# Grouping tokens by context expert ahead of the first stage of a two-stage MoE kernel

## The edit

The token ids are sorted first: VectorE counts the tokens of each ctx expert, three small matmuls give each token its place, and eight indirect stores write the rows with their token number, mean and variance to a DRAM table in that order. The tiles are read back from it. Eight tiles with one expert each and three extra ones (a second expert at a border within a tile) form 11 items, run as six unrolled pairs with weight columns chosen by a register. Norms of the ctx stage and of stage 2 are partly made by ScalarE. The top-k and the slots are worked out for groups of 3, 2, 2 and 1 tiles. The operands of the base FFN stay in SBUF, so its tiles no longer pass through DRAM. Only nine chunks more than the base ones (12 in all) are split early with ScalarE's help; GpSimd splits the other 15 alone. All eight zero pads are issued by SyncE. The output goes out by indirect stores of GpSimd to each token's own row.

```diff
-    EARLY = 5
+    EARLY = 3
+    PAIRS = [(-1, -2), (-3, 0), (1, 2), (3, 4), (5, 6), (7,)]
+    GROUPS = [(0, 3), (3, 5), (5, 7), (7, 8)]
+    by_ctx = nc.dram_tensor("by_ctx", [N, XR], F32)
...
 # sync
+            sp.wait_ge(o_rows, 2)
+            sp.wait_ge(st_ctx, 16 * NT)
+            for b in range(NX):
+                row = sp.value_load(tab_tr[0:1, b:b + 1], min_val=0, max_val=(NT - 1) * P)
+                sp.dma_start(xe[:, b, :], by_ctx[ds(row, P), :]).then_inc(ld_xe, 16)
+            for half in range(2):
+                t = slice(half * NT // 2, (half + 1) * NT // 2)
+                sp.dma_start(xres[:, t, :], by_ctx[t.start * P:t.stop * P, :].rearrange("(t p) r -> p t r", p=P),
+                             ).then_inc(ld_main, 16)
...
-            for i in range(NT):
-                sp.wait_ge(mixed, i + 1)
-                sp.wait_ge(f_add, i + 1)
-                sp.dma_start(rows_out[:, i, :], xres[:, i, :]).then_inc(st_out, 16)
...
 # gpsimd
+            for i in range(NT):
+                pool.wait_ge(o_stat, i + 1)
+                g.indirect_dma_start(out=by_ctx[:, :], in_=xa[:, i, :], in_offset=None,
+                                     out_offset=bass.IndirectOffsetOnAxis(ap=slot_ctx[:, i:i + 1].bitcast(U32), axis=0),
+                                     ).then_inc(st_ctx, 16)
...
+            for i in range(NT):
+                pool.wait_ge(mixed, i + 1)
+                pool.wait_ge(f_add, i + 1)
+                g.indirect_dma_start(out=flat_out, in_=xres[:, i, 0:D], in_offset=None,
+                                     out_offset=bass.IndirectOffsetOnAxis(ap=xres[:, i, AT_ID:AT_ID + 1].bitcast(U32), axis=0),
+                                     ).then_inc(st_out, 16)
...
 # vector, the ctx stage
+            for q in range(2, NP):
+                a_low(q - 1)
+                gated(q)
+                if q + 1 < NP:
+                    x_low(q + 1)
+                add_y(q - 1)
+                if q >= 3:
+                    norm_low(q - 2)
+                statistics2(q - 1)
...
 # tensor
-            def up(i):
-                pe.wait_ge(a_xh, i + 1)
-                for half in range(2):
-                    c = slice(half * HALF, (half + 1) * HALF)
-                    product(ps_up[:, c], lambda k: cols((xT_hi, xT_lo), k),
-                            lambda k: (c_hi[:, k, c], c_lo[:, k, c]), KC, a_xl, i + 1).then_inc(a_up, 1)
+            def ctx_col(i):
+                if i < 0:
+                    return C_AT - i * D
+                e = pe.value_load(tab_e[0:1, i:i + 1], min_val=0, max_val=EA - 1)
+                return pe.snap(e * D + C_AT)
+            def up(q):
+                pe.wait_ge(a_xh, q + 1)
+                for s, i in enumerate(PAIRS[q]):
+                    col = at_cols[i] = ctx_col(i)
+                    last = product(ps_up[:, s * D:(s + 1) * D], lambda k: cols((xT_hi, xT_lo), s * D + k * P),
+                                   lambda k: (w_hi[:, ds(col + k * FA, D)], w_lo[:, ds(col + k * FA, D)]), KC, a_xl, q + 1)
+                last.then_inc(a_up, 1)
+            for q in range(NP):
+                up(q)
+                if q + 1 < NP:
+                    x_turn(q + 1)
+                if q >= 4:
+                    logits(q - 3)
+                if q > 0:
+                    down(q - 1)
+                if q >= 3:
+                    norm_turn(q - 2)
+                a_turn(q)
```

More of the change, by code:

```diff
@@ L115, in xattn_moe_ffn @@
[L115 to L124, removed]
+        bn2 = bn1
+        mv2 = sb("mv2", [P, NT, 2])
+        veps2 = sb("veps2", [P, NT])
+        rstd2 = sb("rstd2", [P, NT])
@@ L280, in _ @@
[L280 to L283, removed]
+                sp.dma_start(raw_slot(h), chunk_src(h)).then_inc(ld_raw[h], 16)
+            load_chunk(0)
+            load_chunk(1)
+            sp.wait_ge(k_zero, 1)
+            sp.dma_start(xs[DUMMY * P:(DUMMY + 1) * P, :], zeros[:, :]).then_inc(st_dummy, 16)
+            sp.wait_ge(o_rows, 2)
+            sp.wait_ge(st_ctx, 16 * NT)
@@ new lines, in _ @@
+            for b in range(NX):
[5 more added lines that the diff above has]
+                             ).then_inc(ld_main, 16)
+            for h in range(2, RAW):
+                load_chunk(h)
@@ L284, in _ @@
+            sp.dma_start(ys[RT_LEAST * P:RT_TILES * P, :].rearrange("(t p) d -> p t d", p=P),
+                         zeros[:, :].unsqueeze(1).to_broadcast([P, RT_TILES - RT_LEAST, D])).then_inc(st_zero, 16)
+            for h in range(RAW, EARLY_CH):
                 load_chunk(h)
             sp.wait_ge(t_ends, 1)
[L287 to L291, removed]
+            for e in range(E):
+                end = sp.value_load(ends_i[0:1, e:e + 1], min_val=0, max_val=(DUMMY - 1) * P)
+                sp.dma_start(xs[ds(end, P), :], zeros[:, :]).then_inc(st_pad, 16)
@@ new lines, in _ @@
+            g.memset(after[:, :], 1.0).then_inc(k_tri, 1)
+            g.memset(ones[:, :], 1.0).then_inc(k_sort, 1)
+            pool.wait_ge(k_tri, 2)
+            cut(before, 1, -1, ALU.is_gt, k_sort)
+            cut(after, -1, 1, ALU.is_gt, k_sort)
+            g.memset(ident[:, :], 0.0).then_inc(k_id, 1)
+            g.iota(xa[:, :, AT_ID:AT_ID + 1].rearrange("p i a -> p (i a)").bitcast(I32), pattern=[[1, NT]], base=0,
+                   channel_multiplier=NT).then_inc(k_sort, 1)
+            pool.wait_ge(k_id, 1)
@@ new lines, in scatter @@
+            def scatter(group):
+                pool.wait_ge(r_slot, group + 1)
+                for i in range(*GROUPS[group]):
+                    for k in range(TOPK):
+                        g.indirect_dma_start(out=xs[:, :], in_=xa[:, i, 0:D], in_offset=None,
+                                             out_offset=bass.IndirectOffsetOnAxis(ap=slots[:, i, k:k + 1].bitcast(U32), axis=0),
+                                             ).then_inc(st_rows, 16)
+            low_part(0)
+            pool.wait_ge(n1_extra, 1)
@@ new lines, in _ @@
+            g.tensor_tensor(rstd1[:, 0:NX], veps1[:, 0:NX], neg_half[:, 0:NX], ALU.pow).then_inc(n1_rstd, 1)
+            pool.wait_ge(n1_var, 1)
+            g.tensor_tensor(rstd1[:, NX:], veps1[:, NX:], neg_half[:, :], ALU.pow).then_inc(n1_rstd, 1)
+            for h in range(1, 4):
+                low_part(h)
+            root2(1)
+            for h in range(4, 6):
+                low_part(h)
+            root2(2)
+            for h in range(6, 8):
+                low_part(h)
+            root2(3)
@@ L397, in load_late @@
+            low_part(8)
+            root2(4)
+            scatter(0)
+            root2(5)
+            for group in range(1, len(GROUPS)):
+                scatter(group)
+            for h in range(9, EARLY_CH):
+                low_part(h)
             def load_late(h):
@@ new lines, in silu, with a_high, less_mean @@
+            def silu(q):
+                n = len(PAIRS[q]) * D
+                act.wait_ge(a_up, q + 1)
+                a.activation(hid[:, 0:n], ps_up[:, 0:n], ACT.Silu).then_inc(a_silu, 1)
+            def a_high(q):
+                n = len(PAIRS[q]) * D
+                act.wait_ge(a_at, q + 1)
+                high(aT_hi[:, 0:n], ps_at[:, 0:n], a_ah)
+            def less_mean(q):
+                act.wait_ge(r_var, mains_to[q])
+                for i in mains[q]:
+                    a.activation(xa[:, i, 0:D], xres[:, i, 0:D], ACT.Identity, bias=less2[:, i:i + 1]).then_inc(r_less, 1)
@@ L500, in _ @@
+            act.wait_ge(n1_rstd, 2)
+            norm1(3, 1)
+            norm1(4, 2)
             silu(0)
             x_high(1)
-            chunks(0)
+            norm1(5, 3)
+            norm1(6, 4)
+            norm1(7, 5)
             a_high(0)
@@ L505, in _ @@
             x_high(2)
-            chunks(1)
-            with act.Fori(2, NT - 1) as i:
-                step(i)
-                high_chunk(i + (FIRST_CH[2] - 2))
-            step(NT - 1, nxt=False)
-            chunks(NT - 1)
+            high_chunk(2)
+            high_chunk(3)
+            a_high(1)
+            silu(2)
+            x_high(3)
+            high_chunk(4)
+            for q in range(3, NP):
+                a_high(q - 1)
+                less_mean(q - 2)
+                silu(q)
+                if q + 1 < NP:
+                    x_high(q + 1)
+                over_spread(q - 2)
+                norm_high(q - 2)
+                if q == 3:
+                    high_chunk(5)
+                if q == 4:
+                    high_chunk(6)
+                    high_chunk(7)
+            high_chunk(8)
             def fx_high(t):
-                act.wait_ge(f_xT, t + 1)
-                high(xT_hi[:, :], ps_xT[:, 0:D], f_xh)
+                act.wait_ge(f_xT, moved_tile(t) + 1)
+                high(xT_hi[:, 0:D], ps_xT[:, 0:D], f_xh)
             def gate(t):
@@ L536, in _ @@
-            a_high(NT - 1)
-            fx_high(0)
-            norm_high(NT - 2)
-            keep(NT - 2)
-            gate(0)
-            norm_high(NT - 1)
```

(181 more changed lines are left out.)

833 lines of the change are left out of this document (377 added, 456 removed).

## What the kernel has to compute

```python
# stage 1: hidden = layernorm(x); E = 4, F = D = 256, VOCAB = 12500
tid = jnp.clip(token_ids, 0, VOCAB - 1)
expert_ids = jnp.minimum(tid // (VOCAB // E), E - 1)
for e in range(E):
    g = silu(einsum('bsd,fd->bsf', hidden, Wg[e]))
    u = einsum('bsd,fd->bsf', hidden, Wu[e])
    y = einsum('bsf,df->bsd', g * u, Wd[e])
    out = where((expert_ids == e)[..., None], y, out)
x = x + out
# stage 2: h = layernorm(x); 8 experts, top 2, I = 512
base_y = silu_mul(h @ base_gate_up) @ base_down
w, idx = top_k(softmax(h @ gate_w), 2);  w = w / w.sum(-1)
out = sum over e of comb[:, e] * (silu_mul(h @ expert_gate_up[e]) @ expert_down[e])
x = x + out + base_y
```

## The kernel as it stood

| what | value |
|---|---|
| median of 3 runs | 289.93 us (289.26 to 292.24) |
| the profiled execution's own time | 290.61 us |
| its span on the core | 289.0 us |
| busy: PE / DVE / ACT / POOL | 232.6 / 154.8 / 105.9 / 132.5 us |
| first up product of the ctx stage starts | 14.20 us |
| last down product of the ctx stage ends | 95.57 us |
| first routed tile's up product starts | 134.16 us |
| second routed tile's up product starts | 148.29 us |
| routed stage, middle: from one up product to the next | 4.85 us |
| PE idle before the last routed slot's down product | 12.53 us, until 263.47 us |

### One profiled run, no edit

The page is one execution under the profiler, slowest core; times in us unless marked ns, Lnnn a source line. Parts: engine busy times, 40 slices in busy tenths (PEclk is TensorE's granted clock), DMA queues, the critical chain, the costliest instruction groups (busy, mean ns, idle before and its releaser), DMA issues.

```text
span 289.0 us, 5166 instructions
## 1 busy us (share of the span) xinstructions
PE 232.6 (81%) x1380; PEld 203.1 (70%) x1381; DVE 154.8 (54%) x401; ACT 105.9 (37%) x190; POOL 132.5 (46%) x106
## 2 busy tenths in 40 slices
PE   0589878877974798559699999999999999505993
PEld 0569767866964686458589898989898988405882
DVE  1579899999688538973413333333333332102575
ACT  2556544443431264307223434343434342003330
POOL 3059743356246375924100999999600006770000
PEclk9999999999898979959979999999999999965899
DMA  6726622422332446500811354341212123431131
GB/s 203 294 104 218 225 68 91 129 70 75 109 105 75 133 164 190 174 20 18 304 44 41 78 171 145 110 144 36 72 36 71 38 67 105 121 106 54 36 111 54
DMA packets 21484, 31.89 MB, mean 110 GB/s; under 512 B 2688, under 2 KB 17408, under 8 KB 21472
## 3 DMA queue, kind: packets, MB, share of 16 engines
q1 hardware_dynamic: 18496, 22.43, 23.8%
q0 software_dynamic: 2976, 9.31, 9.8%
HBM read 22.43 MB, written 9.31 MB: 110 GB/s over the span
## 4 chain that ended last, share of the span: by engine, by line
PE 66%; DVE 12%; another core or an unknown queue 6%; DMA 6%; issue 5%; ACT 2%; SPq 1%; DVEq 0%; ACTq 0%
PE ps_up L887 32%; PE ps_dn L887 23%; PE ps_at L876 6%; DMA x_in<-rows_in 4%; DVE t_used L792 3%; DMA raw<-in_ctx_dram 2%; PE ps_xT L876 2%; DVE aT_lo L568 2%; DVE xn L628 1%; PE ps_x L876 1%; DVE both L692 1%; DVE xres L841 1%; ACT hid L477 1%; PE ps_up L899 1%
## 5 line engine op out<-in xcount | busy, mean ns | idle before, releaser
L357 POOL TENSOR_TENSOR w_lo<-raw,w_hi 128x1024 fp32r<-128x1024 f32 x27 | 64.2, 2392 | 10.1 <-ACT w_hi L441 9.4
L568 DVE TENSOR_TENSOR aT_lo<-ps_at,aT_hi 128x512 fp32r<-128x512 f32 (+1 forms) x39 | 31.1, 797 | 56.9 <-ACT aT_hi L441 56.6
L887 PE MATMUL ps_up<-w_lo,xT_hi 128*128 (+1 forms) x156 | 54.7, 433 | 2.1 <-DVE w_lo L568 2.0
L887 PE MATMUL ps_up<-w_hi,xT_lo 128*128 (+1 forms) x156 | 50.7, 407 | 0.0
L887 PE MATMUL ps_up<-w_hi,xT_hi 128*128 (+1 forms) x156 | 50.1, 404 | 0.0
L887 PE MATMUL ps_dn<-w_lo,aT_hi 128*128 128x256 f32 (+1 forms) x188 | 33.4, 309 | 13.2 <-ACT aT_hi L441 13.2
L736 DVE TENSOR_TENSOR hid<-hid,ps_up 128x512 f32<-128x512 f32 x31 | 21.3, 686 | 42.3 <-PE ps_up L887 37.4
L441 ACT ACTIVATE aT_hi<-ps_at 128x512 fp32r<-128x512 f32 (+1 forms) x39 | 26.7, 685 | 35.8 <-PE ps_at L876 34.8
L887 PE MATMUL ps_dn<-w_hi,aT_lo 128*128 128x256 f32 (+1 forms) x188 | 31.4, 300 | 6.9 <-DVE aT_lo L568 6.9
L887 PEld LDWEIGHTS ps_dn<-w_lo,aT_hi 128*128 128x128 f32 x188 | 26.2, 198 | 13.9 <-issue 12.7
L887 PEld LDWEIGHTS ps_up<-w_hi,xT_lo 128*128 128x128 f32 x156 | 30.8, 197 | 7.0
(11 more groups left out here) (118 smaller groups left out, 253.3 us busy)
## 6 DMA issues: line engine op xcount, KB each, us to landing
raw<-_ffn_expert_gate_up_dram SPq DMA_DIRECT2D x10, 512.0 KB, 4.1
x_in<-rows_in SPq DMA_DIRECT2D x31, 128.0 KB
raw<-_ffn_expert_gate_up_dram POOLq DMA_DIRECT2D x6, 512.0 KB, 3.8
rows_done<-y_out SPq DMA_DIRECT2D x23, 128.0 KB
raw<-n_L_ffn_expert_down_dram SPq DMA_DIRECT2D x5, 512.0 KB, 3.4
raw<-n_L_ffn_expert_down_dram POOLq DMA_DIRECT2D x3, 512.0 KB, 4.1
raw<-in_ctx_dram SPq DMA_DIRECT2D x1, 1024.0 KB, 6.7
raw<-_L_ffn_base_gate_up_dram SPq DMA_DIRECT2D x2, 512.0 KB, 7.8
```

The costliest lines, as they stand in the source:

```text
L357: g.tensor_tensor(w_lo[:, w:w + CH], raw[:, (h % RAW) * CH:(h % RAW + 1) * CH], w_hi[:, w:w + CH], ALU.subtract).then_inc(w_los, 1)
L568: v.tensor_tensor(out, src, hi, ALU.subtract).then_inc(done, 1)
L887: last = m(dst, lhs(k)[a], rhs(k)[b], start=(n == 0 and k == 0), stop=(n == len(parts) - 1 and k == ks - 1))
```

## Expected

The prediction took the round through silu, gating, turning and splitting, and DVE (VectorE), to bound the ctx stage, no longer PE (TensorE). Its terms summed as 290 - 40 + 14 - 3 + 1 = 262 us, range 251 to 275.

## On the chip

The edit saved 5.3% of the run time.

The changed kernel took 276.17 us (median of 10 runs, 274.47 to 278.29); the kernel before took 292.12 us beside it (median of 10). The ratio is 0.9473, with a 95% interval of 0.9419 to 0.9526: 5.3% faster. The profiled execution took 275.58 us, its span 273.8 us, against 289.0 us.

| from, to | before | after | difference |
|---|---|---|---|
| start to first ctx up product | 14.2 us | 28.6 us | +14.4 |
| to the end of the last ctx down product | 81.4 | 42.5 | -38.9 |
| to the first routed up product | 38.6 | 43.6 | +5.0 |
| to the up product of the 22nd routed slot | 106.8 | 106.1 | -0.7 |
| to the down product after the long wait at the gathers | 22.5 | 22.3 | -0.2 |

A forecast was written before the change was run, and what follows sets the result against it.

The forecast's parts named there:

- The ctx stage, -40 us: Ctx stage: with one-expert pairs PE no longer bounds it; 6.5 to 7 us a pair, 41 us for six, 40 us less.
- The sort, +14 us: Ahead of the ctx stage: eight indirect stores and loading back put the first product at 28 us, 14 us lost.
- The phase between the stages, -3 us: Base tiles: no DRAM trips or per-tile top-k, a VectorE stall like the 7.34 us one expected again; 3 us gained.
- The indirect output, +1 us: End of the kernel: output by indirect stores was to cost 1 us more.
- The routed stage, no change: Routed stage: unchanged, as GpSimd's 15 late chunks take 72 us, within its 111 us.
- The wait at the gathers, no change: End of the routed stage: the 13.71 us stall was expected to stay.
- The way to a slower kernel: Sort costs 28 us, a pair still 10.2 us: about 297 us; chance of slower by over 1% was 0.04.

## Afterwards

### Why the prediction was right in its direction and wrong in its size

The prediction was 262 us with a range of 251 to 275; 276.2 us were measured, just above it. The cause of the gain is the ctx stage, which fell from 81.4 to 42.5 us once each token went through one expert instead of four; the prediction had that. Two of its small terms were wrong by 8 and 5 us, the phase between the stages and the way out, and in both GpSimd's indirect stores cost what it had not priced.

- **The ctx stage, -40 us.** Measured -38.9. The reason, that TensorE no longer bounds the stage and the round of small steps and VectorE do, held in the main: of the chain of waits TensorE has 49 of the 81 us of the stage before and 8 of the 42 us after, and VectorE with 15 us, ScalarE with 9 and GpSimd with 7 have most of the rest. But TensorE is still the fullest engine of the stage (34.5 of 42.3 us, VectorE 30.1), and from 40 to 50 us it is busy for 9.4 of 10 us, so it is close to the limit again. A run of the old loop with one expert's products took 8.1 us a tile instead of 10.2, with VectorE the fullest engine (busy 38.5 of 44.3 us in its middle) although TensorE ran at half its clock. So the smaller products gave 16 us of the gain; the other 23 lie between that run and the changed kernel, in the pairs, the moved work and a higher clock, and were not taken apart. The 6.5 to 7 us forecast for a pair (measured: 7.1) were an estimate that no row had given, so that the closeness of this term is in part luck.
- **The sort, +14 us.** Measured +14.4: the first product came at 28.57 us, forecast for 28. Eight indirect stores ran on GpSimd from 8.3 to 18.3 us, the last landed at 19.8, and the loads, a root, a norm and turns filled the rest.
- **The phase between the stages, -3 us. This step failed.** Measured +5.0. It set a gain from fewer DRAM trips and no top-k per tile against a stall of VectorE beside GpSimd, and put the indirect stores of the token rows at nothing. The stall came (5.33 us). What was missed is that the grouped top-k bunches these 16 stores right behind the ctx stage, where the kernel before had ten of them within that stage. They fill GpSimd's line from 74.3 to 96.6 us, so that a root of a tile's variance, which takes 0.6 us, came 8 us late and TensorE idled for 5.84 us. Putting the root first did not help (277.8 us), for two reasons: ScalarE and VectorE then started 4.2 and 7.6 us after the TensorE work they waited for had ended, and VectorE's stall beside GpSimd grew to 7.70 us. Keeping GpSimd's subtractions back until VectorE's tables were ready took that stall away and 3.2 us (277.8 to 274.7). The late starts went only when the indirect stores did: the stretch from the first base to the first routed product fell from 44.2 to 33.1 us and the kernel from 274.7 to 265.3 us. Plain stores of the same bytes by SyncE brought no late start back (266.8 us), though they made the first routed tile's load later. No run spread the 16 stores out again, so it is argued and not shown that their bunching is what costs.
- **The indirect output, +1 us. This term was mis-sized.** Measured +6.4. With plain stores of SyncE in the place of GpSimd's indirect ones the kernel took 271.3 us instead of 276.2, and ended 2.2 us after the last addition instead of 8.8.
- **The routed stage, no change.** Measured -0.7 us over the middle of it. GpSimd's 15 late chunks stayed off the path, as said; the margin is thin, for in the run without indirect stores, where the stage began earlier, TensorE waited 4.46 us for them.
- **The wait at the gathers, no change.** 22.3 against 22.5 us from the 22nd slot's up product to the down product behind the wait; TensorE's idle time there is 12.51 us, against 12.53.
- **The way to a slower kernel** was a sort of 28 us and a round of 10.2 us. Neither came: 14.4 us, and about 7.1 us a round.

The measured terms add up to the new span, as they must: 289.0 + 14.4 - 38.9 + 5.0 + 6.4 - 2.1 = 273.8 us. The 2.1 us are the three small gains in the rest of the program: 0.7 in the routed stage, 0.2 at the gathers, 1.2 up to the last addition.

The stall of VectorE has a rule beside it. The Trainium skill (SBUF — State Buffer, "Who interferes with whom") says that VectorE and GpSimd share a pair of ports that one of them holds for a whole instruction, and that a tensor_scalar in a two-port mode, or an instruction of VectorE with two inputs in SBUF beside one of GpSimd that reads SBUF, contends for it. The traces agree in kind: a tensor_scalar on 23 numbers took 5.33 us beside GpSimd's subtractions and 0.21 us with GpSimd kept back, a subtraction of two inputs in SBUF 7.70 us and 0.15 us. In which mode the tensor_scalar ran, no row shows. In both cases VectorE did not get in between three subtractions of GpSimd that followed each other, and went on when the last ended.

### What to carry to other kernels

When work is regrouped, look at what the small steps between the groups leave behind: here 16 indirect stores came in a row right behind the stage, and the same kernel without them was 9.4 us faster. Where an engine's queue holds a short step that others wait for (a root) and long ones that nobody waits for yet, order them by who waits, and check that no other wait stands right behind the one that is removed. Before sorting data so that each tile needs one expert, price the way in and the way out as well: they cost 21 of the 39 us that the stage gained.

### What the runs showed of the hardware

- While GpSimd issues indirect stores back to back (0.96 us each, 1.26 us apart), ScalarE and VectorE can start 4.2 and 7.6 us after the records end the TensorE instruction that they wait for (these ends are modelled in the profile). VectorE went on 1.1 to 1.2 us after GpSimd's tenth store of the burst, in two kernels. Without the stores, or with plain stores by SyncE of the same size, they start within 0.1 us. Which part of the path does this (GpSimd's own work on a store, the queues, or the semaphores) stays open. A port wait alone does not explain it for ScalarE, since by the same section of the Trainium skill's SBUF page ScalarE never waits for another engine's ports; no run here took this apart.
- A VectorE instruction on 23 numbers took 5.33 us beside three GpSimd subtractions in a row (6.94 us together), until the last had ended, and 0.21 us without them; one with two inputs of 128 x 8 numbers took 7.70 us and 0.15 us.
- The kernel whose last store is an indirect one of GpSimd ended 8.8 us after its last addition, against 2.2 us with a plain store of SyncE; no DMA packet moved in the last 5.8 us.
- With one expert's products in the old loop, TensorE was busy for 11.2 of the 20.8 us up to 35 us at a granted clock of 0.62, and ran at 0.50 from there to 79 us, where the kernel before had 0.94 over 35 to 96 us. The stage still became 16 us shorter, with VectorE busy for 87% of its middle.
